# Attention hops of a graph network: arrival of gathered rows reported by GpSimd and awaited by a number from the walk's table

**Trace summary.** The page is one execution under the profiler, slowest core; times in us unless marked ns, Lnnn a source line. Parts: engine busy times, 40 slices in busy tenths (PEclk is TensorE's granted clock), DMA queues, the critical chain, the costliest instruction groups (busy, mean ns, idle before and its releaser), DMA issues. The chain is left out here.

```text
span 4790.4 us, 64977 instructions
## 1 busy us (share of the span) xinstructions
PE 3085.0 (64%) x16330; PEld 2286.4 (48%) x16331; DVE 3398.6 (71%) x8703; ACT 2111.9 (44%) x5600; POOL 1748.2 (36%) x1694
## 2 busy tenths in 40 slices
PE   6888888894344544545534555445553888779877
PEld 2444444483344444444424444444452887545543
DVE  8888888723777777778647777777776887453344
ACT  4555555532455555455323333333334887232331
POOL 0000000161777777773067777777500000021110
PEclk7999999995555555555555555555555555689988
DMA  0000000111222222221032222222203000000000
GB/s 20 0 0 0 0 0 0 70 82 33 61 65 65 61 65 63 62 65 45 5 67 65 65 61 65 65 65 63 53 14 151 1 1 2 11 4 1 4 2 14
DMA packets 136356, 183.63 MB, mean 38 GB/s; under 512 B 48555, under 2 KB 109908, under 8 KB 135188
## 3 DMA queue, kind: packets, MB, share of 16 engines
q0 software_dynamic: 50048, 77.77, 7.3%
q1 hardware_dynamic: 85140, 84.60, 6.5%
q10 hardware_dynamic: 896, 18.10, 0.9%
HBM read 158.02 MB, written 22.33 MB: 38 GB/s over the span
## 5 line engine op out<-in xcount | busy, mean ns | idle before, releaser
L1111 POOL DMA_INDIRECT adjacency<-dram_table,sorted_dst x1564 | 1573.1, 1006 | 824.0 <-issue 476.1
L1135 PE MATMUL bank<-adjacency 128*128 x3520 | 779.3, 419 | 487.8 <-ACT adjacency L1167 487.8
L1135 PEld LDWEIGHTS bank<-adjacency 128*128 128x128 f32 x3520 | 759.1, 332 | 531.4 <-issue 531.4
L1180 ACT ACTIVATE adjacency<-adjacency 128x128 f32<-128x128 bf16 x1760 | 536.1, 394 | 55.9 <-DVE adjacency L1232 55.6
L1160 PE MATMUL bank<-ident,adjacency 128*128 128x128 f32 x440 | 122.7, 434 | 634.5 <-DVE adjacency L1294 634.5
L1880 PE MATMUL bank<-adjacency,cheb_parts 128*128 128x512 f16 (+1 forms) x2100 | 435.9, 367 | 52.3 <-ACTq L96 31.4
L663 ACT ACTIVATE adjacency<-bank 128x400 f32 x590 | 296.8, 503 | 318.5 <-PE bank L635 313.0
L2149 POOL TENSOR_TENSOR cheb_y<-cheb_y,cheb_gain 128x512 f32<-128x512 f32 (+1 forms) x21 | 24.1, 1149 | 1096.6 <-DVE cheb_y L2065 1096.6
L1172 ACT ACTIVATE adjacency<-adjacency 128x4 f32<-128x4 f32 x110 | 22.7, 207 | 896.0 <-DVE adjacency L1249 896.0
L1160 PEld LDWEIGHTS bank<-ident,adjacency 128*128 128x128 f32 x440 | 78.7, 217 | 677.5 <-DVE adjacency L1294 677.5
L1167 ACT ACTIVATE adjacency<-adjacency 128x2048 f32<-128x2048 f32 x110 | 210.2, 1911 | 418.6 <-DVE adjacency L1207 418.6
(11 more groups left out here) (473 smaller groups left out, 6532.9 us busy)
## 6 DMA issues: line engine op xcount, KB each, us to landing
adjacency<-dram_src_rows SPq DMA_DIRECT2D x440, 128.0 KB
adjacency<-dram_table,sorted_dst POOLq DMA_INDIRECT x1564, 2.5
dram_adjacency<-adjacency ACTq DMA_DIRECT2D x1, 17600.0 KB, 46.3
adjacency<-dram_adjacency SPq DMA_DIRECT2D x1, 15387.5 KB, 40.3
dram_table<-adjacency SPq DMA_DIRECT2D x2, 1212.5 KB, 12.1
adjacency<-dram_adjacency SPq DMA_DIRECT2D x1, 2212.5 KB, 15.1
dram_nodes<-x_nodes SPq DMA_DIRECT2D x1, 800.0 KB, 3.4
x_nodes<-dram_nodes SPq DMA_DIRECT2D x1, 800.0 KB, 4.3
```

Of the source, the lines that this page charges most:

```text
L1111: pool.indirect_dma_start(ring[:, j % (RG * TG), :], None, dram["table"], bass.IndirectOffsetOnAxis(ap=S.dst_i[:, j:j + 1], axis=0)).then_ ...
L1135: ins = pe.matmul(sums[b % 2][:, s * W1:(s + 1) * W1], reach[:, b % 3, s, t, :], ring[:, bass.ds(at_r[s], TG), :][:, t, 0:W1], start=(t == ...
L1180: ins = act.activation(reach[:, b % 3, s, t, :], hot[:, b % 2, s, :, t], ACT.Identity, scale=-FAR, bias=score[:, b % 2, s * TG + t:s * TG ...
```

**Old kernel.**

- time, median of 3 runs: 4790.25 us (4789.52 to 4792.82)
- profiled execution, own time: 4791.7 us
- span of its profile: 4790.4 us
- VectorE busy over the span: 3398.6 us (71%)
- TensorE busy over the span: 3085.0 us (64%)
- ScalarE busy over the span: 2111.9 us (44%)
- GpSimd busy over the span: 1748.2 us (36%), of it 1573.1 us on line 1111

**Task.**

```python
def _agg(entity_emb, relation_emb, W, head, tail, edge_type):      # 100000 edges, 32 relations
    a_input = jnp.concatenate([entity_emb[head], entity_emb[tail]], axis=-1)
    e = jnp.sum(a_input @ W * relation_emb[edge_type], axis=-1)
    e = jax.nn.leaky_relu(e, 0.2)
    m = jax.ops.segment_max(e, head, num_segments=n)
    ex = jnp.exp(e - m[head])
    denom = jax.ops.segment_sum(ex, head, num_segments=n)
    alpha = ex / denom[head]
    return jax.ops.segment_sum(entity_emb[tail] * alpha[:, None], head, num_segments=n) + entity_emb
for _ in range(2):                                                  # the hops
    ent = _l2_normalize(_agg(ent, relation_emb, W, head, tail, edge_type))
    entity_res_emb = 0.5 * entity_res_emb + ent
# layer 4: deg = segment_sum(ones, src)
```

**Modification.** GpSimd keeps at most three groups in flight beyond the one it issues, by four semaphores in turn. Ahead of the gathers of group g it waits until group g - 3 has landed, and adds 4 to one semaphore, `tails_arrived`. VectorE loads one number per batch from a new table `S.due` (the walk's entry of the batch's last step, plus an offset) into a register and waits for that semaphore to reach it; the four waits by step are gone there and on TensorE. The counting of edges moves from the first hop to the second. Three rows used to prepare the walk move to a part of the memory that is reused.

```diff
+LATE, TURNS = 3, 4
-    tails = [k.sig(f"tails{r}", 16) for r in range(8)]
+    tails, arrived = [k.sig(f"tails{r}", 16) for r in range(TURNS)], k.sig("tails_arrived", TG)
-    landed = lambda g: tails[g % 8].at(sum(tiles[g % 8:g + 1:8]) - 1)
+    landed = lambda g: tails[g % TURNS].at(sum(tiles[g % TURNS:g + 1:TURNS]) - 1)
     def on_pool(pool):
         for g in range(NG):
             burst = g // SB
+            if g >= LATE:
+                report(pool, g - LATE)
             if g % SB == 0:
                 if burst >= 2:
                     pool.wait_ge(looked.sem, looked.at(burst - 2))
                 if burst >= 3:
                     pool.wait_ge(lane_turned.sem, lane_turned.at(burst - 3))
-            if g >= 8:
-                pool.wait_ge(tails[g % 8].sem, landed(g - 8))
...
+        for g in range(NG - LATE, NG):
+            report(pool, g)
+
+    def report(pool, g):
+        pool.wait_ge(tails[g % TURNS].sem, landed(g))
+        pool.sem_inc(arrived.sem, TG)
...
                 at_r = steps(pe, S.slots, (slice(0, 1),), b, RG * TG - TG)
-                for s in range(SB):
-                    g = min(b * SB + s, NG - 1)
-                    pe.wait_ge(tails[g % 8].sem, landed(g))
                 pe.wait_ge(weighed.sem, weighed.at(b))
...
-            elif hop == 0:
+            elif hop == 1 and stage == 4:
                 act.wait_ge(own_made.sem, own_made.at(b))
...
                 at_r = steps(dve, S.slots, (slice(0, 1),), b, RG * TG - TG)
-                for s in range(SB):
-                    g = min(b * SB + s, NG - 1)
-                    dve.wait_ge(tails[g % 8].sem, landed(g))
+                last = b * SB + SB - 1
+                (due,) = load_row(k, dve, S.due[0:1, hop, last:last + 1], hop * TP + TG, hop * TP + TP)
+                dve.wait_ge(arrived.sem, due)
                 dve.wait_ge(typed_made.sem, typed_made.at(b))
...
-            elif stage == 4 and hop == 0:
+            elif stage == 4 and hop == 1:
                 at_j = blocks(dve, b)
                 dve.wait_ge(own_counted.sem, own_counted.at(b * SB + SB - 1))
...
+    S.due = keep("walk_due", [1, 2, S.walk.shape[2]], I32)
...
+        for hop in range(2):
+            dve.tensor_scalar(S.due[:, hop, :], S.walk_f[:, :], float(hop * TP + TG), None, ALU.add)
```

More of the change, by code:

```diff
@@ L1111, in on_pool @@
                 pool.indirect_dma_start(ring[:, j % (RG * TG), :], None, dram["table"],
-                                        bass.IndirectOffsetOnAxis(ap=S.dst_i[:, j:j + 1], axis=0)).then_inc(tails[g % 8].sem, 16)
+                                        bass.IndirectOffsetOnAxis(ap=S.dst_i[:, j:j + 1], axis=0)).then_inc(tails[g % TURNS].sem, 16)
+        for g in range(NG - LATE, NG):
[3 more added lines that the diff above has]
+        pool.sem_inc(arrived.sem, TG)
     def on_sp(sp):
@@ L1199, in on_dve @@
         dve.memset(acc, 0.0)
-        if hop == 0:
+        if hop == 1:
             dve.memset(S.degree[:, :], 0.0)
@@ L1309, in hop_edges @@
     k.meet("pe dve act pool sp")
-    for r in range(8):
+    for r in range(TURNS):
         for e in (k.sp, k.dve, k.act, k.pe):
-            e.wait_ge(tails[r].sem, tails[r].at(sum(tiles[r::8]) - 1))
-        tails[r].close(sum(tiles[r::8]))
+            e.wait_ge(tails[r].sem, tails[r].at(sum(tiles[r::TURNS]) - 1))
+        tails[r].close(sum(tiles[r::TURNS]))
+    arrived.close(NG)
     for e in (k.act, k.pe, k.pool, k.sp):
@@ L1318, in hop_edges @@
         s.close(batches)
-    for s in (rise_made, largest, added, rows_in) + ((own_counted, counts) if hop == 0 else ()):
+    for s in (rise_made, largest, added, rows_in) + ((own_counted, counts) if hop == 1 else ()):
         s.close(BSTEPS)
@@ L1380, in layer_attention @@
     S.slots = keep("walk_slots", [1, S.walk.shape[2]], I32)
-    S.walk_f, S.slots_f, S.lap = [keep(n, [1, S.walk.shape[2]], F32) for n in ("walk_groups", "walk_slots_f", "walk_lap")]
+    S.due = keep("walk_due", [1, 2, S.walk.shape[2]], I32)
     S.step_src = keep("step_src", [P, BSTEPS, TG], BF16)
@@ L1388, in layer_attention @@
     w_t, rel_t = first("w_t", [D, 2, D], F32), first("rel_t", [D, NREL], F32)
+    S.walk_f, S.slots_f, S.lap = [first(n, [1, S.walk.shape[2]], F32) for n in ("walk_groups", "walk_slots_f", "walk_lap")]
     ent = keep("ent", [P, NB, D], F32)[:, :, :]
```

**Estimate beforehand.** VectorE's 1040 us a hop was to bound the kernel, over GpSimd's 1019 us, where the sum was 1131 us. 91 - 26 gave 65 to 80 us a hop, about 140 us in two: 4650 us, between 4590 and 4715 us.

**Outcome.** Faster: a run takes 3.2% less time than it did.

The changed kernel takes 4636.84 us (median of four runs, 4636.33 to 4638.33) against 4790.18 us, a ratio of 0.968 with an interval of 0.966 to 0.970: 153 us less.

What follows compares the result with a forecast made beforehand.

Steps and rivals of the forecast that it cites:

- The two paces: Per hop: 49 bursts of GpSimd gathers, 1019 us, against 55 VectorE batches, 1040 us; before, they summed to 1131 us.
- The gain of 65 to 80 us a hop: Each hop was to save 91 us less 26 us of costs, given as 65 to 80 us.
- Two terms on the cost side: Late reports, some 10 us at a hop's start, and VectorE's register load, 16 us a hop; together 26 us.
- two of the sum: Per hop: VectorE's turns, 55 x 18.9 = 1040 us, and GpSimd's gathers, 49 x 20.8 = 1019 us.
- A report was to come three groups late: GpSimd's reports of landed groups: about 16 us late instead of 2.5 us, costing some 10 us at a hop's start.
- The load of the number into a register: VectorE's new load per batch: it may cost 0.3 us a turn, 16 us a hop.
- A turn of VectorE: VectorE's time per batch: falls towards 18.6 us without waiting for rows; 18.9 us was used for the 55 batches.
- The gathers of a hop: GpSimd's gathers: sixteen take about 20.8 us, so 49 bursts take 1019 us a hop.
- the two costs that did not come: Late reports, some 10 us at a hop's start, and the register load, 16 us a hop.
- The counting nearly cancels: Counting of edges, 15.1 + 17.4 us in 24 turns, only changes hops, so its effect nearly cancels.
- The way to a slower kernel: Reports cost GpSimd over 0.6 us each, stretching gathers by more than 120 us a hop: about 4810 us; slower had chance 0.06.

**Why the prediction was right.**

**The main cause: the walk no longer trails the gathers.** The 153 us come from the number that a batch waits for. With the reports and the moved counting kept, but the fixed group min(i, 195) awaited again, the kernel took 4806.6 us; with the walk's own group it took 4636.8 us. Step by step, moving the counting alone took 9 us (4790.2 to 4780.9 us), the new form of the wait with the fixed group cost 26 us (4806.6 us), and the walk's group then took 170 us. The fixed wait held batch 48 until the last group had landed, and six batches were still to do: VectorE's last pick of scores (its multiply of gathered scores by the type masks) came 120.5 us behind the last gather in the first hop and 117.2 us in the second. With the walk's group a step may use every group that the block edges have left it, and the last pick came 6.7 and 57.2 us behind the last gather.

**The two paces.** The prediction set 1019 us of GpSimd's gathers against 1040 us of VectorE's turns in a hop, of which the longer would now count, where the gathers and six turns behind them had added up to 1131 us. The spans show this in the main: from the first pick to the last it was 1128.4 and 1109.5 us in the two hops before, and 1033.8 and 1055.0 us after. That VectorE would be the slower of the two came true in the second hop only. There its picks took 1055.0 us and the gathers 1019.5 us; it waited for reports 3 times, all in its first turns, 16.5 us in all, and its own work set the pace. In the first hop the gathers took 1049.5 us, longer than the picks, and the walk ran close behind them to the end; over 500 us of it VectorE's waits for gathered rows fell from 36.3 us in 24 turns to 4.9 us in 26.

**The gain of 65 to 80 us a hop** came as 1128.4 - 1033.8 = 94.6 and 1109.5 - 1055.0 = 54.5 us. The difference of the two is the counting, some 20 us, which the first hop lost and the second got. Two terms on the cost side were too large, and two of the sum too small:

- A report was to come three groups late, about 16 us instead of 2.5 us. It does not come late at all: over the 196 reports of the first hop the median lies 2.5 us behind the start of the group's last gather, and the latest 4.7 us. By the order of the program, too, the lateness is two groups and not three, for GpSimd reports group g - 3 before it issues group g: eight gathers, about 10 us (so two groups, too, are in flight beyond the one that is issued). The first report ran at 1179.9 us, although it stands behind twelve gathers in the program and only the sixth was starting:

```profile
L1119 POOLq EVENT_SEMAPHORE  x196: 17/17/17, 1179.9 to 2226.1; - x196
```

```profile
1177.42 0.94 POOL L1112 DMA_INDIRECT adjacency<-dram_table,sorted_dst  x1 [0.30 <-issue]
1178.67 0.94 POOL L1112 DMA_INDIRECT adjacency<-dram_table,sorted_dst  x1 [0.30 <-issue]
1179.91 1.76 POOL L1112 DMA_INDIRECT adjacency<-dram_table,sorted_dst  x1 [0.30 <-DMA adjacency<-dram_table,sorted_dst]
```

  GpSimd's sequencer had passed the next gathers on and stood at the wait already, so it reported 2.5 us after the first group's last gather began (1177.42), which is the landing time. The first pick came 22.4 us behind the first gather, against 23.1 us before. The page "Advanced Engine Details and Errata" of the Trainium skill, section "Engine Queue Depths", gives GpSimd a queue of 8 instructions; the trace agrees, with six gathers passed on and not begun when this report ran, and never more than seven at a report of this hop.
- The load of the number into a register was to cost 0.3 us a turn, 16 us a hop. No such gap is there: picks that did not wait for a report follow the operation before them directly, and the idle time ahead of them in the changed kernel is all put down to reports (26.6 and 16.5 us).
- A turn of VectorE was put at 18.9 us, where the working from the rows had given 18.6. With the waits that are left it is 1033.8 / 54 = 19.1 us without the counting and 1055.0 / 54 = 19.5 us with it. This took back 13 and 34 us over the 54 turns.
- The gathers of a hop were put at 1019 us, from 77 gathers in 100 us, which is 20.8 us for sixteen. The 0.94 us and the gap of 0.30 us named beside it make just under 20 us; the rest is gathers that take longer, which the prediction did not name and whose number differs from hop to hop. The hops' gathers took 1049.5 and 1019.5 us.

So the closeness of the sum, about 140 us against 153 us, is in part luck. Without the two costs that did not come it would have been 91 us a hop, 182 us in two, and the longer turns and gathers took some of that back.

**"The counting nearly cancels"** held. Moved alone, it made the kernel 9 us faster, 0.998 of the time before (0.997 to 0.999); put back into the first hop of the changed kernel, with a bounds assertion on the loaded number, it made it 6.5 us slower. It adds about 20 us to whichever hop it is in.

**The way to a slower kernel**, reports that cost GpSimd over 0.6 us each, did not come: a report takes 17 ns of the sequencer and the gap before a gather is still 0.30 us. Yet the form of the wait is not free. With the fixed group awaited through reports the kernel was 26 us slower than with the fixed group awaited by four semaphores, both counting in the second hop. In the profiles 20 us of these are longer gathers in the first hop (1033.5 against 1013.8 us from first to last, with the same 238.1 us of idle time before them). Why they are longer in the new form was not tried.

**What to carry to other kernels.**

Where a consumer waits for a bound that is known at build time, look at how much it has left to do once the producer has finished: that trail (here 120 us a hop) is what a number read at run time can win, and no more than the slower of the two paces allows. Set the two paces side by side first; after the change the slower of the two is the limit, here GpSimd's gathers in one hop and VectorE's own work in the other. Do not take small work for free because its engine waits: the counting cost its hop about 20 us before the change as after it. A wait that stands behind later work in the program is not late by that work if the sequencer runs ahead of its engine: read from the trace when it ran.

**What the runs showed of the hardware.**

Gathers are not of one length. Most take 0.94 us, but some take about 1.5 to 1.9 us. In the changed kernel 115 of the 782 gathers of the first hop took over 1.2 us, and 65 of the second; 101 and 58 of these lie beside VectorE's maxima over pairs (L1294, L1298) and its one-hot masks (L1304), which read two inputs from SBUF. The kernel after, VectorE and GpSimd at one such place:

```profile
1898.78 0.94 POOL L1112 DMA_INDIRECT adjacency<-dram_table,sorted_dst  x1 [0.30 <-issue]
1899.55 1.23 DVE L1294 TENSOR_TENSOR adjacency<-adjacency 128x1024 f32<-128x1024 f32 x1 [0.71 <-ACT adjacency L1184]
1900.02 1.57 POOL L1112 DMA_INDIRECT adjacency<-dram_table,sorted_dst  x1 [0.30 <-DMA adjacency<-dram_table,sorted_dst]
1900.81 0.69 DVE L1298 TENSOR_TENSOR adjacency<-adjacency 128x512 f32<-128x512 f32 x1
1901.42 1.22 DVE L1304 TENSOR_TENSOR adjacency<-iota_st,step_src 128x2048 bf16<-128x2048 bf16 x1
1901.90 1.56 POOL L1112 DMA_INDIRECT adjacency<-dram_table,sorted_dst  x1 [0.30 <-issue]
1902.56 2.28 DVE L1211 TENSOR_TENSOR adjacency<-adjacency,bank 128x2048 f32<-128x2048 f32 x1
1903.77 0.94 POOL L1112 DMA_INDIRECT adjacency<-dram_table,sorted_dst  x1 [0.30 <-issue]
...
1906.26 0.94 POOL L1112 DMA_INDIRECT adjacency<-dram_table,sorted_dst  x1 [0.30 <-DMA adjacency<-dram_table,sorted_dst]
1906.32 0.90 DVE L1223 TENSOR_TENSOR adjacency<-adjacency 128x128 f32<-128x128 bf16 x4 [1.48 <-POOLq L1119]
```

In the changed kernel the hop with the shorter turns of VectorE had the longer gathers, 1049.5 against 1019.5 us, and with the counting put back into the first hop it was the other one, 1055.0 against 1022.2 us. So a hop's gathers have no fixed length, and it does not follow simply from how much VectorE waits. Against the kernel before with the counting moved, which counts in the same hop, the gathers took 1049.5 instead of 1013.8 us in the first hop, without the counting, and 1019.5 instead of 1027.0 us in the second, with it. In the first hop the new form of the wait alone, with the fixed group, had already made them 1033.5 us, although VectorE waited 117.4 us for rows there and 98.0 us with the old form. What sets how many gathers are slowed was not tried. The page "GPSIMD Engine Reference" of the Trainium skill, section "1. Specifications", has GpSimd share its SBUF interfaces with VectorE and names two SBUF inputs as a case of contention; the trace agrees in part, with 1.57 and 1.56 us for the two gathers beside such operations, but 0.94 us beside the picks (L1223), which read two inputs from SBUF as well; of the gathers beside picks none took over 1.1 us in either hop. No run took such an operation away to show it by itself.
